# Convolution of an audio tower: each tap's three fp16 products stacked into two on 128 rows

## The chip, the cores and the metric

The kernel runs on one core of one Trainium2 chip. The metric is the device time of one execution in microseconds. "The span" is the time from the first to the last instruction of the profiled execution.

## The reference

The input x is 64 sequences of 256 steps with 80 channels. The first layer joins five neighbouring steps (a convolution of 5 taps), followed by relu and a normalisation with statistics over all sequences and steps:

```python
g = x[:, idx, :].reshape(B, 252, 5 * 80)          # B = 64, idx = five neighbouring steps
y = relu(jnp.einsum('blk,ok->blo', g, W) + b)      # W is 128 x 400
h = (y - mean(y, (0, 1))) * rsqrt(var(y, (0, 1)) + EPS) * gamma + beta
h = h + softmax_attention(layernorm(h))            # 8 heads, band bonus
h = top2_expert_ffn(h)                             # 8 experts of 256
h = h + linear_attention(h)                        # 8 heads, values of 64
out = causal_attention_and_gated_experts(h)        # 8 experts of 512
```

(The four lines behind the first layer are shortened to their names; residual and layer normalisations are left out.)

## The kernel before

All sequences are worked in 32 pairs. The kernel has two parts. The first, the convolution stage, goes over all 32 pairs and writes relu(y) to a scratch in memory (`y_scratch`), since the normalisation needs the statistics over everything. The second part then runs the four later layers pair by pair in an order written out by hand in strings (`PE_START`, `PE_ROUND` and so on); the change doesn't touch it, and it takes most of the time.

To get fp32 accuracy from fp16 products, every operand is split into a high part (its fp16 rounding) and a low part (the rest, in fp16). A product is then three: high by high, low by high, high by low (`mm3`, L1315 to L1317). In the convolution stage this is, for pair (k, u), k from 0 to 15 and u 0 or 1:

- SP loads the pair's input into one of four slots `x_in`, steps on partitions, 4 tiles of 80 channels (`load_x`, L452). A slot is loaded again when the pair four before has been transposed, which is two rounds k ahead of its use.
- TensorE transposes four tiles, so that the 80 channels lie on partitions, into PSUM bank `pf` (`turn_input`, L1329).
- ScalarE casts them to `xf_hi` (L724), VectorE subtracts to make `xf_lo` (L924). Rows 80 to 127 of both are zero, from two memsets of GpSimd at the start (L602, L603).
- TensorE makes 5 taps x 3 products of 504 columns into `pa0` (`taps`), the taps being shifted views of the same input.
- ScalarE applies bias and relu (`relu`, L731), SP stores the result (L456), VectorE takes its statistics (L930).

TensorE's order is: transpose (k, 1), products (k, 0), transpose (k+1, 0), products (k, 1). Between these, all weights of the kernel are fetched in nine pieces, the first with the convolution's weights, the others of 1826 columns each, and split in the same way: a cast on ScalarE (`high_of_piece`, L717) and a subtraction on VectorE (`low_of_piece`, L914). Pieces 1 and 2 are split in rounds 0 and 1, the others in rounds 3, 5, 7, 9, 11 and 13.

GpSimd at the start makes the identity for the transposes, signals `ident_built`, then adds a start value to each of the semaphores of the second part (`from_start`, one instruction each), and then builds the constants of that part (L612, L597), until `consts_built`. A memset or select of these is followed by a wait for its own end (`const`).

## Time and profile before

| | |
|---|---|
| median of 3 runs | 4110.01 us (4109.32 to 4114.44) |
| the profiled execution | 4117.0 us, span 4115.3 us |
| TensorE matmul busy | 3969.7 us, 96% |
| VectorE | 3329.8 us, 81% |
| ScalarE | 2840.7 us, 69% |
| GpSimd | 2549.7 us, 62% |
| mean granted clock of TensorE | 0.994 |

Busy shares are averages over the whole span, of which the convolution stage is about the first 126 us. In timelines, a row gives a start, a duration, the engine (PE TensorE, PEld its weight loads, DVE VectorE, ACT ScalarE, POOL GpSimd, SPq the queue that issues loads and stores), the line of the kernel and what is written from what; "[x <-y]" is the idle time before it and what ended it. A matmul's duration includes its way through the array, so that successive ones overlap; their spacing is read from the starts.

### The profile page before, as it was taken

What the parts mean: (1) busy time and instruction counts of PE and PEld (TensorE: products, weight loads), DVE (VectorE), ACT (ScalarE), POOL (GpSimd) and SP (SyncE); (2) the same over time, 40 slices, a digit from 0 to 9 for tenths busy, and PEclk for the clock granted to TensorE, in tenths of its full rate; (3) what the DMA queues carried; (4) which work ended last, traced back from release to release, by engine and by line L of the source; (5) the groups of instructions that cost most, each with busy time, mean ns of one, the idle gap of its engine ahead of it and who ended that gap; (6) DMA issues with size and microseconds to landing.
All of it is one profiled execution on the core that took longest, in us unless ns stands there. A gap on an engine that the chain in (4) does not pass through costs nothing.

```text
span 4115.3 us, 104222 instructions
## 1 busy us (share of the span) xinstructions
PE 3969.7 (96%) x40901; PEld 2888.2 (70%) x40901; DVE 3329.8 (81%) x9263; ACT 2840.7 (69%) x4857; POOL 2549.7 (62%) x2496
## 2 busy tenths in 40 slices
PE   9889999999999999999999999999999999999988
PEld 4457677777767777777777777777777777777766
DVE  4478888888888888888888888888888888888866
ACT  4347777777777777777777677777767777777744
POOL 2246666666666666666666666666666666666646
PEclk9999999999999999999999999999999999999989
DMA  6111110001111010111101011110001111001100
GB/s 183 46 29 29 32 32 27 22 17 32 32 32 32 20 28 17 32 32 32 32 17 30 18 32 32 32 32 17 22 27 32 32 32 31 17 19 29 30 16 6
DMA packets 137273, 127.63 MB, mean 31 GB/s; under 512 B 29008, under 2 KB 135568, under 8 KB 136784
## 3 DMA queue, kind: packets, MB, share of 16 engines
q1 hardware_dynamic: 136784, 120.97, 10.2%
q8 instruction: 324, 5.31, 0.5%
q14 instruction: 165, 1.35, 0.1%
HBM read 71.12 MB, written 49.55 MB: 29 GB/s over the span
## 4 chain that ended last, share of the span: by engine, by line
PE 70%; DVE 20%; DMA 3%; SPq 2%; issue 2%; ACT 2%; POOL 1%; DVEq 0%; ACTq 0%
PE pf L1315 12%; PE pf L1317 11%; PE pf L1316 11%; PE pa L1568 9%; DVE h L1299 4%; PE pa L1460 3%; PE pa L1361 3%; DVE hid_hi L1285 3%; PE pa L1315 3%; PE pa L1317 3%; PE pa L1316 3%; PE pa L1549 3%; PE pa L1446 3%; DVE row_max L1247 2%; SPq L510 2%
## 5 line engine op out<-in xcount | busy, mean ns | idle before, releaser
L701 POOL TENSOR_TENSOR hid_lo<-hid,hid_hi 128x504 f16<-128x504 f32 x1536 | 1789.2, 1179 | 889.5 <-DVE hid_hi L1285 888.6
L897 ACT ACTIVATE hid<-pf,vec 128x504 f32<-128x504 f32 x1536 | 1025.2, 678 | 505.8 <-PE pf L1317 454.1
L1315 PE MATMUL pf<-w_hi,hid_hi 128*126 128x128 f16 x6144 | 1147.2, 225 | 42.4 <-DVE h L1299 38.3
L1317 PE MATMUL pf<-w_hi,hid_lo 128*126 128x128 f16 x6144 | 1121.9, 221 | 0.0
L1316 PE MATMUL pf<-w_lo,hid_hi 128*126 128x128 f16 x6144 | 1121.5, 221 | 0.0
L1315 PEld LDWEIGHTS pf<-w_hi,hid_hi 128*126 128x126 f16 x6144 | 843.5, 137 | 197.8 <-DVE h L1299 106.1
L1285 DVE CAST hid_hi<-hid 128x504 f16<-128x504 f32 x1536 | 799.1, 540 | 87.4 <-ACT hid L897 87.0
L1316 PEld LDWEIGHTS pf<-w_lo,hid_hi 128*126 128x126 f16 x6144 | 845.4, 138 | 30.3
L1317 PEld LDWEIGHTS pf<-w_hi,hid_lo 128*126 128x126 f16 x6144 | 847.4, 138 | 0.0
L1299 DVE SCALAR_TENSOR_TENSOR h<-pf,gates,h 126x128 f32<-126x128 f32 x2048 | 572.8, 342 | 52.7 <-PE pf L1317 52.5
L665 POOL TENSOR_TENSOR pt<-pt,band 126x262 f32<-126x262 f32 x512 | 358.6, 716 | 373.0 <-ACT pt L803 372.9
L1315 PE MATMUL pf<-xf_hi,w_hi 128*128 128x504 f16 x1536 | 579.2, 377 | 2.3 <-DVE xf_lo L1269 1.1
L1317 PE MATMUL pf<-xf_hi,w_lo 128*128 128x504 f16 x1536 | 577.9, 376 | 0.0
L1316 PE MATMUL pf<-xf_lo,w_hi 128*128 128x504 f16 x1536 | 577.8, 376 | 0.0
L1568 PE MATMUL pa<-v,pt 126*126 126x65 f32 x3072 | 391.4, 278 | 1.5 <-DVE o L1184 1.4
L1568 PEld LDWEIGHTS pa<-v,pt 126*126 126x126 f32 x3072 | 365.0, 193 | 18.4 <-issue 18.3
L803 ACT ACTIVATE pt<-pa 126x504 f32<-126x504 f32 x512 | 278.4, 589 | 139.0 <-PE pa L1446 138.0
L1092 DVE TENSOR_REDUCE minus_max<-pa 126x2 f16<-126x504 f32 x512 | 329.6, 682 | 19.1 <-PE pa L1422 15.9
L897 ACT ACT_TABLE_LOAD x247 | 316.9, 1283 | 4.4
L1317 PEld LDWEIGHTS pf<-xf_hi,w_lo 128*128 128x128 f16 x1536 | 150.0, 98 | 177.5 <-issue 1.3
L1175 DVE TENSOR_SCALAR den<-pa 126x4 f32<-126x4 f32 x256 | 40.9, 160 | 252.9 <-PE pa L1568 251.2
L1194 DVE TENSOR_TENSOR pt<-pa,causal 126x504 f32<-126x504 f32 x256 | 173.3, 677 | 64.2 <-PE pa L1549 62.7
(215 smaller groups left out, 7431.0 us busy)
## 6 DMA issues: line engine op xcount, KB each, us to landing
qk_spread<-terms SPq DMA_DIRECT2D x224, 126.0 KB, 2.6
qk_spread<-terms SPq DMA_DIRECT2D x192, 63.0 KB, 2.3
y_scratch<-hid SPq DMA_DIRECT2D x32, 252.0 KB, 2.1
y_in<-y_scratch SPq DMA_DIRECT2D x32, 252.0 KB, 3.2
terms<-qk_hi SPq DMA_DIRECT2D x32, 252.0 KB, 2.3
terms<-qk_lo SPq DMA_DIRECT2D x32, 252.0 KB, 2.4
qk_spread<-terms SPq DMA_DIRECT2D x32, 252.0 KB
terms<-ot_hi SPq DMA_DIRECT2D x32, 252.0 KB, 2.4
```

The lines of the kernel that those rows point to most:

```text
L665: nc.gpsimd.tensor_tensor(strip, strip, band[0:TILE], ALU.mult).then_inc(S0["p_band"], 1)
L701: nc.gpsimd.tensor_tensor(hid_lo[:, c % 8], hid[:, c % HIDS], hid_hi[:, c % 8], ALU.subtract).then_inc(hid_lo_done[c % 2], 1)
L803: nc.scalar.activation(pt[0][0:TILE, i % 8], pa0[0:TILE, i % 2, 0:TOK], ACT.Exp, scale=HEAD ** -0.5).then_inc(S0["p_exp"], 1)
L897: nc.scalar.activation(hid[:, c % HIDS], pf[:, c % 2, 0:TOK], func, bias=vec[:, bias:bias + 1]).then_inc(F["hid_ready"], 1)
L1092: nc.vector.tensor_reduce(minus_max[0:TILE, 2 * b:2 * b + 2, hd // 2, 64 * (hd % 2) + MAX_ROW], pa0[0:TILE, i % 3, 0:TOK].rearrange("p (t ...
L1194: nc.vector.tensor_tensor(pt[1][0:TILE, i % 4].rearrange("p (t q) -> p t q", t=4), pa1[0:TILE, 0, 0:TOK].rearrange("p (t q) -> p t q", t=4 ...
L1285: nc.vector.tensor_copy(hid_hi[:, c % 8], hid[:, c % HIDS]).then_inc(F["hid_hi_done"], 1)
L1299: last = nc.vector.scalar_tensor_tensor(h[0:TILE, i], pf[0:TILE, 2, i * D:(i + 1) * D], gates[0:TILE, kind, i, e:e + 1], h[0:TILE, i], ALU ...
L1315: nc.tensor.matmul(out, ah, bh, start=start, stop=False, skip_group_check=skip)
L1316: nc.tensor.matmul(out, ah, bl, start=False, stop=False, skip_group_check=skip)
L1317: return nc.tensor.matmul(out, al, bh, start=False, stop=stop, skip_group_check=skip)
L1568: last = nc.tensor.matmul(pa1[0:TILE, 1, first:first + wide], factors[:, cols(blk)], v1[0:TILE, 2 * b + kt, hd], start=(t == 0), stop=(t = ...
```

## The change

Each tap's three products become two. The three terms are stacked on the 128 partitions. 80 channels x 3 terms are 240 rows, which fit in 2 x 128 = 256:

- The product `x_low_high` by `w_hi`: rows 0 to 63 the low parts of channels 0 to 63, rows 64 to 79 the high parts of channels 64 to 79, rows 80 to 127 those of channels 0 to 47, all against high weights.
- The product `x_high_low` by `w_lo`: rows 0 to 31 the high parts of channels 48 to 79, rows 32 to 95 those of channels 0 to 63, rows 96 to 111 the low parts of channels 64 to 79, and 16 rows against zero weights. `w_lo` holds low weights in rows 16 to 95 and high weights in rows 0 to 15 and 96 to 111, so that every channel gets its three terms once.

For this each tile's 80 channels are written 2.2 times in a row in `x_in` (`PERIODS` = 176 elements): the load fills 80, and GpSimd copies 80 and 16 more (`double`). Two sets of four transposes then take columns 0 to 127 and 48 to 175 of each tile, into `pf` and `pa1`. ScalarE casts both, VectorE subtracts on rows 0 to 63 of the one and 96 to 127 of the other. Per pair this is 10 products for 15, 8 transposes for 4, two casts for one, two subtractions for one, and two copies on GpSimd. The convolution's weights come by five loads in place of one, and are cast and subtracted by three engines' instructions in place of two.

The subtractions of the other eight weight pieces move from VectorE to GpSimd, in two halves of 913 columns, one round later. GpSimd's constants are dealt out over rounds 0 to 12, each behind the doublings of the round. The memsets of `xf_hi` and `xf_lo` are gone. The increments of the semaphores keep their place, which now is ahead of the first doubling.

The core of the diff:

```diff
...
+LOW_ROWS, SECOND, HIGH_ROWS = 64, 48, 96
+PERIODS = SECOND + 128
+TAP_LOADS = 5
...
             def load_x(k, u):
...
-                sp.wait_ge(T["x_turned"], n(k * 2 + u - 3))
+                sp.wait_ge(T["x_turned"], n((k * 2 + u - 3) * 2))
...
-            load_piece(0)
+            load_taps()
...
-            const(nc.gpsimd.memset(xf_hi[:], 0.0))
-            const(nc.gpsimd.memset(xf_lo[:], 0.0))
             pool.sem_inc(ident_built, 1)
             for s in from_start:
                 pool.sem_inc(s, START)
             pool.sem_inc(started, 1)
...
+            def double(k, u):
+
+                slot = k % 2 * 2 + u
+                tiles = x_in[slot].rearrange("p (t c) -> p t c", t=TILES)
+                pool.wait_ge(x_loaded[slot], n.plain((k // 2 + 1) * 32))
+                nc.gpsimd.tensor_copy(tiles[:, :, CHANNELS:2 * CHANNELS], tiles[:, :, 0:CHANNELS])
+                nc.gpsimd.tensor_copy(tiles[:, :, 2 * CHANNELS:PERIODS],
+                                      tiles[:, :, 0:PERIODS - 2 * CHANNELS]).then_inc(T["x_doubled"], 1)
+
+            def low_of_half_piece(i, half):
+                c = half_piece(i, half)
+                if half == 0:
+                    pool.wait_ge(w_hi_done, i + 1)
+                first = half * (PIECE // 2)
+                low = nc.gpsimd.tensor_tensor(w_lo[:, c], staging[i % 2][:, first:first + PIECE // 2], w_hi[:, c],
+                                              ALU.subtract)
+                if half == 1:
+                    low.then_inc(w_lo_done, 1)
+
+            def constants(k):
+                if k == 0:
+                    const(nc.gpsimd.memset(ident16[:], 0.0))
+                    keep(ident16[:], 0, [[-1, 128]], 1, 1.0, ALU.not_equal)
+                elif k == 1:
+                    const(nc.gpsimd.memset(qk16[0][:], 0.0))
+                elif k == 2:
+                    const(nc.gpsimd.memset(qk16[1][:], 0.0))
+                elif k in (3, 4):
+                    row = (MAX_ROW, 64 + MAX_ROW)[k - 3]
+                    keep(k16[0].rearrange("p g t -> p (g t)"), -row, [[0, GROUPS * TOK]], 1, 1.0, ALU.not_equal)
...
+            double(0, 0)
+            double(0, 1)
+            for k in range(PAIRS // 2 - 1):
+                i = piece_split_at(k - 1) if k else None
+                double(k + 1, 0)
+                if i is not None:
+                    low_of_half_piece(i, 0)
+                double(k + 1, 1)
+                if i is not None:
+                    low_of_half_piece(i, 1)
+                constants(k)
             pool.sem_inc(consts_built, 1)
...
-                act.wait_ge(T["x_turned"], n(p + 1))
+                act.wait_ge(T["x_turned"], n(2 * p + 1))
                 act.wait_ge(T["y_pre"], n(p - 1))
-                nc.scalar.copy(xf_hi[0:CHANNELS, u], pf[0:CHANNELS, u]).then_inc(T["x_hi_done"], 1)
+                nc.scalar.copy(x_low_high[:, u], pf[:, u]).then_inc(T["x_hi_done"], 1)
+                act.wait_ge(T["x_turned"], n(2 * p + 2))
+                nc.scalar.copy(x_high_low[:, u], pa1[:, u]).then_inc(T["x_hi_done"], 1)
...
-                dve.wait_ge(T["x_hi_done"], n(p + 1))
-                nc.vector.tensor_tensor(xf_lo[0:CHANNELS, u], pf[0:CHANNELS, u], xf_hi[0:CHANNELS, u],
-                                        ALU.subtract).then_inc(T["x_lo_done"], 1)
+                dve.wait_ge(T["x_hi_done"], n(2 * p + 1))
+                nc.vector.tensor_tensor(x_low_high[0:LOW_ROWS, u], pf[0:LOW_ROWS, u], x_low_high[0:LOW_ROWS, u],
+                                        ALU.subtract)
+                dve.wait_ge(T["x_hi_done"], n(2 * p + 2))
+                nc.vector.tensor_tensor(x_high_low[HIGH_ROWS:128, u], pa1[HIGH_ROWS:128, u],
+                                        x_high_low[HIGH_ROWS:128, u], ALU.subtract).then_inc(T["x_lo_done"], 1)
...
-                if piece_split_at(k) is not None:
-                    low_of_piece(piece_split_at(k))
...
-                pe.wait_ge(x_loaded[slot], n.plain((k // 2 + 1) * 32))
+                pe.wait_ge(T["x_doubled"], n(p + 1))
                 pe.wait_ge(T["x_lo_done"], n(p - 1))
-                for i in range(4):
-                    last = nc.tensor.transpose(pf[0:CHANNELS, u, i * 128:(i + 1) * 128],
-                                               x_in[slot][:, i * CHANNELS:(i + 1) * CHANNELS], ident[:])
-                last.then_inc(T["x_turned"], 1)
+                for bank, first in ((pf, 0), (pa1, SECOND)):
+                    for i in range(TILES):
+                        at = i * PERIODS + first
+                        last = nc.tensor.transpose(bank[:, u, i * 128:(i + 1) * 128], x_in[slot][:, at:at + 128],
+                                                   ident[:])
+                    last.then_inc(T["x_turned"], 1)
...
                 for c in range(TAPS):
-                    xs = [v[:, u, :].rearrange("p (b l) -> p b l", b=2)[:, :, c:c + SEQ]
-                          for v in (xf_hi, xf_lo)]
-                    last = mm3(pa0[:, u, 0:TOK].rearrange("p (b l) -> p b l", b=2), W("tok", c * D, D),
-                               xs, c == 0, c == TAPS - 1)
+                    for x, w in ((x_low_high, w_hi), (x_high_low, w_lo)):
+                        last = nc.tensor.matmul(out, w[:, c * D:(c + 1) * D],
+                                                x[:, u, :].rearrange("p (b l) -> p b l", b=2)[:, :, c:c + SEQ],
+                                                start=c == 0 and w is w_hi, stop=c == TAPS - 1 and w is w_lo)
                 last.then_inc(T["y_pre"], 1)
...
```

## Rows read from the trace of the kernel before

**Rows 1.** Busy time by stretch, middle of the stage: length, engines, clock, DMA share, GB/s.

```profile
...
50.00:75.00 25.00, 25.00 (x133) 13.15 (x131) 12.84 (x16) 11.26 (x16) 0.00 (x0) 1.00 0.61 186
...
```

**Rows 2.** Timeline of one pair: start us, us, engine, line, what.

```profile
...
17.59 0.60 PE L1329 MATMUL pf<-ident,pt 128*80 128x128 f32 x4
...
18.03 0.38 PE L1315 MATMUL pa<-xf_hi,w_hi 128*128 128x504 f16 x1
...
21.23 0.60 PE L1329 MATMUL pf<-ident,pt 128*80 128x128 f32 x4
...
```

**Rows 3.** Groups by line from 13 to 126.3 us: busy, mean, idle before.

```profile
...
L930 DVE BATCH_NORM_STATS2 bn_part<-hid 128x6 f32<-128x504 f32 x31 | 21.2, 684 | 49.1 <-ACT hid L731 49.0
L731 ACT ACTIVATE hid<-pa,vec 128x504 f32<-128x504 f32 x31 | 21.1, 680 | 62.3 <-PE pa L1317 62.3
L924 DVE TENSOR_TENSOR xf_lo<-pf,xf_hi 80x512 f16<-80x512 f32 x31 | 20.8, 670 | 5.4 <-ACT xf_hi L724 5.4
...
L724 ACT CAST xf_hi<-pf 80x512 f16<-80x512 f32 x31 | 17.7, 570 | 5.6 <-DMA rows<-in_rows 5.6
...
```

**Rows 4.** Timeline of the start of the execution.

```profile
...
1.34 1.93 SPq L452 DMA_DIRECT2D pt<-in_x  x4
...
3.15 0.95 POOL L603 MEMSET xf_lo<- 128x1024 f16 x1
...
5.63 1.90 PE L1329 MATMUL pf<-ident,pt 128*80 128x128 f32 x8 [5.63 <-DVE w_lo L914]
...
11.65 0.61 PE L1317 MATMUL pa<-xf_hi,w_lo 128*128 128x504 f16 x1
...
12.07 0.41 PE L1315 MATMUL pa<-xf_hi,w_hi 128*128 128x504 f16 x1
...
13.38 0.60 PE L1329 MATMUL pf<-ident,pt 128*80 128x128 f32 x4
...
14.49 0.20 POOL L612 MEMSET ident<- 128x128 f16 x1 [10.39 <-issue]
...
14.62 1.72 ACT L717 CAST w_hi<-o 128x1826 f16<-128x1826 f32 x1
...
16.37 2.06 DVE L914 TENSOR_TENSOR w_lo<-o,w_hi 128x1826 f16<-128x1826 f32 x1 [0.81 <-ACT w_hi L717]
...
```

**Rows 5.** Timeline, last product of the convolution.

```profile
...
125.97 0.38 PE L1317 MATMUL pa<-xf_hi,w_lo 128*128 128x504 f16 x1
...
```

**Rows 6.** Timeline of TensorE later on, around eight transposes.

```profile
...
426.99 0.60 PE L1392 MATMUL pa<-ident,pt 128*126 128x128 f32 x4
...
427.86 0.38 PE L1315 MATMUL pf<-xf_hi,w_hi 128*128 128x504 f16 x1
...
```

**Rows 7.** Groups by line and shape on GpSimd, whole execution.

```profile
...
L701 POOL TENSOR_TENSOR hid_lo<-hid,hid_hi 128x504 f16<-128x504 f32 x1536 | 1789.2, 1179 | 889.5 <-DVE hid_hi L1285 888.6
...
L690 POOL TENSOR_TENSOR o<-v 126x1024 f32<-126x1024 f32 x32 | 64.0, 1999 | 2.1 <-ACT v L856 2.1
...
L677 POOL COPY h<-h 126x512 f32<-126x512 f32 x32 | 19.5, 608 | 3.0 <-DVE h L1299 3.0
L612 POOL MEMSET qk_spread<- 128x6048 f16 x1 | 5.1, 5137 | 0.1
...
```

**Rows 8.** Busy time by stretch, granted clock (PEclk) after TensorE stood.

```profile
...
132.00:134.00 2.00, 1.44 (x6) 1.14 (x7) 0.31 (x1) 0.27 (x1) 0.00 (x0) 0.50 0.03 9
138.00:140.00 2.00, 2.00 (x12) 1.17 (x11) 0.00 (x0) 0.96 (x3) 0.44 (x1) 0.90 0.35 56
192.00:194.00 2.00, 1.02 (x5) 0.96 (x6) 0.00 (x0) 0.92 (x3) 0.00 (x0) 0.75 0.00 0
196.00:198.00 2.00, 2.00 (x19) 1.42 (x18) 0.61 (x4) 0.28 (x2) 0.00 (x0) 0.89 0.04 8
...
```

**Rows 9.** Timeline of TensorE, the resumptions after it stood.

```profile
...
132.56 1.09 PE L1392 MATMUL pa<-ident,pt 128*126 128x128 f32 x4 [6.22 <-DVE pt L1060]
...
192.98 1.10 PE L1361 MATMUL pa<-ident,xn 126*128 126x126 f32 x4 [2.04 <-ACT xn L763]
...
```

More of the change, by code:

```diff
@@ L55, in piece, with half_piece @@
     return slice(TAPS * D + (i - 1) * PIECE, TAPS * D + i * PIECE)
+def half_piece(i, half):
+    first = piece(i).start
+    return slice(first + half * (PIECE // 2), first + (half + 1) * (PIECE // 2))
 def piece_split_at(k):
@@ L314, in program @@
         xf_lo = sb("xf_lo", [128, 2, 512], F16)
+        x_low_high, x_high_low = xf_hi, xf_lo
         gates_all = sb("gates", [128, 2, TILES * EXPERTS])
@@ L380, in program @@
         y_tile = (hid[:, 0], hid[:, 1])
-        x_in = [pt[0][:, i] for i in range(4)]
+        pt0_flat = pt[0][:].rearrange("p c t -> p (c t)")
+        x_in = [pt0_flat[:, i * TILES * PERIODS:(i + 1) * TILES * PERIODS] for i in range(4)]
         z = pt[0][:, 0]
@@ L410, in program @@
         spread_sent = [sem("spread_sent0"), sem("spread_sent1")]
-        T = {name: sem(name) for name in "x_turned x_hi_done x_lo_done y_pre y_ready y_stats".split()}
+        T = {name: sem(name) for name in "x_doubled x_turned x_hi_done x_lo_done y_pre y_ready y_stats".split()}
         both = ("ln_stats ln_aggr var_ready rstd_ready shift_ready xn_ready turned hi_ready lo_ready q_proj k_proj "
@@ L607, in _ @@
             pool.sem_inc(started, 1)
-            for view, value in ((ident16[:], 0.0), (qk16[0][:], 0.0), (qk16[1][:], 0.0),
-                                (band[:], float(np.exp(np.float32(0.1)))), (causal[:], 1.0), (causal_add[:], 0.0),
-                                (earlier[:], 1.0), (minus_half[:], -0.5), (v0[:], 1.0),
-                                (minus_max[:], 0.0), (gate_terms[:], 0.0), (b2[:], 0.0)):
-                const(nc.gpsimd.memset(view, value))
-            keep(ident16[:], 0, [[-1, 128]], 1, 1.0, ALU.not_equal)
@@ L616, in _ @@
-            for row in (MAX_ROW, 64 + MAX_ROW):
-                keep(k16[0].rearrange("p g t -> p (g t)"), -row, [[0, GROUPS * TOK]], 1, 1.0, ALU.not_equal)
-            keep(band[:], BAND, [[-5, 2], [1, BAND_WIDTH]], -1, 1.0)
-            keep(band[:], BAND, [[5, 2], [-1, BAND_WIDTH]], 1, 1.0)
-            keep(causal[:], 0, [[1, TILE]], -1, 0.0)
-            for t in (0, 2):
-                keep(causal_add[:, t, :], 0, [[-1, TILE]], 1, -1e30)
-            keep(earlier[:], -1, [[1, EXPERTS], [-1, EXPERTS]], 0, 0.0)
+            def double(k, u):
[5 more added lines that the diff above has]
+                                      tiles[:, :, 0:PERIODS - 2 * CHANNELS]).then_inc(T["x_doubled"], 1)
@@ new lines, in low_of_half_piece @@
+            def low_of_half_piece(i, half):
[18 more added lines that the diff above has]
+                    keep(k16[0].rearrange("p g t -> p (g t)"), -row, [[0, GROUPS * TOK]], 1, 1.0, ALU.not_equal)
+                elif k == 5:
+                    const(nc.gpsimd.memset(band[:], float(np.exp(np.float32(0.1)))))
+                    keep(band[:], BAND, [[-5, 2], [1, BAND_WIDTH]], -1, 1.0)
+                    keep(band[:], BAND, [[5, 2], [-1, BAND_WIDTH]], 1, 1.0)
+                elif k == 6:
+                    const(nc.gpsimd.memset(causal[:], 1.0))
+                    keep(causal[:], 0, [[1, TILE]], -1, 0.0)
+                elif k == 7:
+                    const(nc.gpsimd.memset(causal_add[:], 0.0))
+                    for t in (0, 2):
+                        keep(causal_add[:, t, :], 0, [[-1, TILE]], 1, -1e30)
+                elif k == 8:
+                    const(nc.gpsimd.memset(earlier[:], 1.0))
+                    keep(earlier[:], -1, [[1, EXPERTS], [-1, EXPERTS]], 0, 0.0)
+                    const(nc.gpsimd.memset(minus_half[:], -0.5))
+                elif k == 9:
+                    const(nc.gpsimd.memset(v0[:], 1.0))
+                elif k == 10:
+                    const(nc.gpsimd.memset(minus_max[:], 0.0))
+                elif k == 11:
+                    const(nc.gpsimd.memset(gate_terms[:], 0.0))
+                elif k == 12:
+                    const(nc.gpsimd.memset(b2[:], 0.0))
@@ L625, in _ @@
+            double(0, 0)
[9 more added lines that the diff above has]
+                constants(k)
             pool.sem_inc(consts_built, 1)
-            pool.wait_ge(bn_step, 4)
+            pool.wait_ge(bn_step, 5)
```

47 lines of the change are left out of this document (32 added, 15 removed).

## The prediction

> **What bounds the kernel now.** I read the timeline of the first 38 us first, because the diff touches only the convolution stage. After it, the same code runs on the same data, so the change can only move the point at which that stage ends. Then I read the busy time by stretch: in the middle of the stage TensorE is busy in all of 25.00 us while VectorE and ScalarE are busy about half and GpSimd not at all [rows 1]. The reader is to see that the stage is TensorE's alone. The timeline of one pair gives its beat: four transposes take 0.44 us from the start of the first to the start of the first product, fifteen products of 504 columns fill the rest, and the next pair's transposes start 3.64 us after these [rows 2]. So one product is (3.64 - 0.44) / 15 = 0.213 us. What the others do per pair comes from the groups by line: ScalarE one copy of 0.570 and one relu of 0.680, VectorE one subtraction of 0.670 and one statistic of 0.684 [rows 3]. Then the start: GpSimd stands from the end of a memset (3.15 + 0.95 = 4.10) until 14.49 with 10.39 us of "issue", the increments of all the later semaphores, and TensorE doesn't wait for it: its first transposes start at 5.63, the transposes of the third pair at 13.38 [rows 4]. The last product of the stage starts at 125.97 and so ends its turn at 126.2 [rows 5]. Check: from 13.38 there are 31 x 15 products and 30 sets of transposes, 31 x 3.20 + 30 x 0.44 = 112.4, which gives 125.8; 0.4 us is a late start of one pair. Every microsecond taken from this chain ends the kernel earlier, unless another queue takes its place.
>
> **TensorE, per pair.** Five of fifteen products go: -5 x 0.213 = -1.07. Four transposes come: the trace has no eight of 128 columns in this stage, but later eight of fp32 with 126 and 128 columns run back to back, starting at 426.99, and the next product starts at 427.86: 0.87 us for eight [rows 6]. The added four cost 0.43 to 0.44, and a pair takes 2.13 + 0.87 = 3.01 instead of 3.64. Both ends of the unknown: 0.109 each by that row; 0.14 each if these weight loads of 128 columns cannot be hidden here, which makes the pair 3.25. I take the row, as it is the same operation. Over 31 x 2.13 + 30 x 0.87 = 92.4 us this replaces 112.4: -20.0 us, the most the change can bring.
>
> **ScalarE and VectorE.** ScalarE gets a second copy of 0.57 per pair, VectorE a second subtraction of 0.67, and loses the 2.06 us weight subtractions [rows 3, 4]. For two pairs ScalarE then has 4 x 0.57 + 2 x 0.68 = 3.64, with a weight cast of 1.72 in eight of the rounds [rows 4] 5.36, and VectorE 4 x 0.67 + 2 x 0.68 = 4.05, against TensorE's 6.02. Both lie under it. In a round without a cast an input is split 3.1 us after TensorE began to turn it (relu, statistic and two subtractions, 0.68 + 0.68 + 1.34, and handovers), and its products are wanted after 0.87 + 2.13 + 0.87 = 3.9. Cost nothing, up to 1 us over the stage if the casts push one late.
>
> **Start.** Four more loads of weights lie on SP's queue ahead of the inputs, at 1.93 / 4 = 0.48 each: 1.9 us; with a short copy behind the subtraction (under 0.5) the first weights, for which TensorE waited until 5.63 before, would be ready near 8 [rows 4]. That would cost some 2.4 us, but it is covered by something longer. The first doubling stands on GpSimd's queue behind the semaphore increments. Its two memsets (1.9 us) are removed, so it is reached at 2.1 + 10.4 = 12.5. A doubling is a copy of 320 and one of 64 elements; the nearest row is a copy of 512 in 0.608 [rows 7], by elements 0.38 and 0.1, with gaps 0.6 us (0.5 to 1.0). TensorE's first transpose moves from 5.63 to 13.3. It begins at the slow pace: before, the products still followed 0.42 apart from 11.65 to 12.07 and 0.21 soon after, that is the slow pace held for 6.5 us after its first work [rows 4]; other resumptions took some 3.4 us (below). Two sets of eight transposes at 0.22 end at 16.8, the ten products of the first pair take 2.1 at the full pace and 3.6 if that comes only 6.5 us after 13.3. The third pair's transposes start at 18.9 to 20.4; I take 19.7 in place of 13.38. That is +6.3 us, less the 0.4 us of lateness that is not repeated.
>
> **GpSimd as the feeder.** It now has, per round of two pairs, 2 doublings (1.2), the two halves of a weight part in eight rounds, and one portion of constants. A half is 913 elements with two inputs: by the row of 504 elements in 1.179, 2.14; by that of 1024 in 1.999, 1.78 [rows 7]. I take 1.98. Two memsets stay long, 5.14 for 6048 elements [rows 7] and by the same rate 3.4 for 4032, and they fall in rounds 1 and 2 together with weight parts 1 and 2. Step by step, with A the start of the third pair's transposes: relu, two copies and the cast of part 1 on ScalarE end at A + 3.9; half 2.0, doubling 0.6, half 2.0, memset 3.5; doubling 0.6, half 2.0, doubling 0.6, half 2.0, memset 5.2; doubling 0.6 = A + 23.1. TensorE wants that doubling (the ninth pair) at A + 6 x 3.01 = A + 18.1. It stands for 5.1 us, of which about 0.5 two pairs earlier. The ends are 3.8 (halves of 1.78, doublings of 0.5) and 7.4 (2.14 and 1.0). Later rounds have at most 1.2 + 4.0 + 1.9 in a round with a part and little in the next, against 12.04 for both, so it does not recur; all parts are done a round before the end.
>
> The stall has a second price. After TensorE stood 6.2 us (to 132.56) and 2.04 us (to 192.98) [rows 9], the granted clock fell to 0.50, 1.2 in place of 2.4 GHz: 0.50 in 132 to 134 and back near 139, 0.75 in 192 to 194 and 0.89 in 196 to 198 [rows 8]. Some 6.5 and 3.4 us at half pace lose 3.2 and 1.7 us. The stall here lies between; I take 2.0.
>
> On one weight part, VectorE's row has 2.06 us [rows 4] and GpSimd's rows give 2 x 1.98. The Trainium skill, GPSIMD Engine Reference, section 4.1, puts elementwise work on VectorE, as GpSimd is about half as fast with two inputs, which speaks against this move; the trace agrees. By its section 3.1, about 2.6 cycles per element, and its clock of 1.2 GHz a half would be 1.98 us, an estimate by that page with which the sum would be the same.
>
> **Sum.** New end of the stage: 19.7 + 92.4 + 5.1 + 2.0 = 119.2, against 126.2: -7.0 us. The profiled execution has a span of 4115.3 and took 4117.0; the median of the runs is 4110.0, 7 below it, and I take the same 7.0 from it: **4103.0 us**. About 0.2%, 8.2 us, is what a measurement can tell from no change.
>
> **Rivals.**
> GpSimd never falls behind: if its memsets and halves overlap the loads better than in my chain, the stall and the clock loss go, and the gain is 14.1, 4096. For it: GpSimd did nothing in the middle of the stage before [rows 1]. Against: two memsets and four halves stand ahead of the ninth doubling in program order.
> A dearer step: transposes at 0.14 (+7.5, though a longer beat takes 1.5 off the stall), doublings of 1.0 (+2), or a copy late on ScalarE in cast rounds. The gain shrinks to 0 to 4: 4108.
> Slower: GpSimd becomes the feeder that sets the pace. A half at p us adds 4 (p - 1.98) to the first stall, and from about 2.5 on also stalls in the six later rounds with a part. By an estimate the gain is gone at 3.3 and at 4.0 the stage ends 10 us later than before, 4120. For it: GpSimd's rows vary and DMA is busy (0.61 of the engines in the middle [rows 1]). Against: 3.3 us would be 3.6 ns per element, and the two rows give 2.0 and 2.3 [rows 7].
> The clock: were the half pace to persist through the stage, each pair would take 6.0 and the time would be some 90 us longer, 4200; it decides from 3 pairs more at half pace. Against: with transposes in every pair the products kept 0.213 through the stage, at a granted clock of 1.00 [rows 1, 2]. The Trainium skill, TensorE: Matmul & The Clock Gate, Part 4, says that transposes do not count as work for the clock as matmuls do; by that the growth of their share from 12% to 29% of a pair would favour this rival.
>
> **How the numbers follow.** Likeliest, one stall with gain 4 to 10 us: 0.58, own range 4100 to 4106. No stall: 0.12. Dearer step: 0.20. GpSimd paces: 0.07. Clock: 0.03. Faster by over 0.2%: 0.4 of the likeliest and all of the no-stall case, 0.36; slower: most of the last two, 0.08; within: 0.56. Range 4096 (no stall) to 4109 (dearer step's end).
>
> **What would show it.** The stage's last product near 119; 3.01 us between transposes of successive pairs; transposes first at 13.3; TensorE waiting about 5 us for a GpSimd copy near 43, with the granted clock at 0.50 after it; halves near 2.0. Wrong would be: no wait for GpSimd there, waits in every second round, or a beat of 3.25.

## The result and the profile after

Six runs each gave a median of 4095.1 us for the changed kernel (4092.9 to 4098.9) and 4109.3 for the one before, a ratio of 0.9966 (95% interval 0.9953 to 0.9979): 14.2 us faster, where 7.0 were forecast, and 0.9 us outside the range. Over more runs the medians are 4095.9 (25 runs, mean 4096.4, standard error 0.6) and 4110.0 (133 runs made beside the experiments, mean 4110.2, error 0.2); the means differ by 13.8. The profiled execution of the changed kernel has a span of 4091.2; it is one of its fastest, as the one of before, 4115.3, is one of its slowest, so their difference of 24 us must not be read as the gain.

The middle of the stage, busy time by stretch: GpSimd is busy for 15.94 of 25 us where it was idle [rows 1], VectorE and ScalarE have gone from 12.8 and 11.3 to 17.

```profile
...
50.00:75.00 25.00, 25.00 (x152) 15.68 (x151) 17.07 (x25) 17.13 (x29) 15.94 (x29) 1.00 0.73 222
...
```

One pair on TensorE: eight transposes from 22.84 to the product at 23.71, 0.87 us, and the next pair 3.00 us after this one, where it was 3.64 [rows 2].

```profile
...
22.84 0.60 PE L1413 MATMUL pf<-ident,pt 128*128 128x128 f32 x4
23.28 0.60 PE L1413 MATMUL pa<-ident,pt 128*128 128x128 f32 x4
23.71 0.38 PE L1424 MATMUL pa<-xf_hi,w_hi 128*128 128x504 f16 x1
...
25.84 0.60 PE L1413 MATMUL pf<-ident,pt 128*128 128x128 f32 x4
...
```

Groups by line, beside [rows 3]: the second cast is L799, the second subtraction L1008, the doubling L635 and L636, the halves of the weight parts L644.

```profile
...
L1008 DVE TENSOR_TENSOR xf_lo<-pa,xf_lo 32x512 f16<-32x512 f32 x32 | 22.3, 697 | 0.6
...
L1005 DVE TENSOR_TENSOR xf_hi<-pf,xf_hi 64x512 f16<-64x512 f32 x32 | 21.8, 683 | 12.5 <-ACT xf_hi L797 11.5
...
L799 ACT CAST xf_lo<-pa 128x512 f16<-128x512 f32 x32 | 19.3, 602 | 0.5 <-PE pa L1413 0.2
L797 ACT CAST xf_hi<-pf 128x512 f16<-128x512 f32 x32 | 18.6, 582 | 12.5 <-PE pf L1413 12.5
...
L644 POOL TENSOR_TENSOR w_lo<-o,w_hi 128x913 f16<-128x913 f32 x8 | 15.4, 1926 | 8.1 <-ACT w_hi L790 8.1
L635 POOL COPY pt<-pt 128x320 f32<-128x320 f32 x32 | 14.4, 451 | 29.1 <-DMA pt<-in_x 18.3 <-issue 10.4
...
L636 POOL COPY pt<-pt 128x64 f32<-128x64 f32 x32 | 7.6, 237 | 0.0
...
```

The start, beside [rows 4]. The first doubling stands behind the same 10.4 us of increments, TensorE's transposes begin at 13.45, the products change from 0.42 to 0.21 apart between 18.15 and 18.77, and the third pair's transposes begin at 19.84. The point at which the pace doubles is not the same in every execution: in three further profiles of the changed kernel the third pair begins at 19.04, 19.18 and 19.04, and in two of the kernel before at 14.45 and 14.34 instead of 13.38.

```profile
...
12.57 0.45 POOL L635 COPY pt<-pt 128x320 f32<-128x320 f32 x1 [10.41 <-issue]
...
13.45 1.08 PE L1413 MATMUL pf<-ident,pt 128*128 128x128 f32 x4 [13.45 <-POOL pt L636]
...
18.15 0.57 PE L1424 MATMUL pa<-xf_lo,w_lo 128*128 128x504 f16 x1
...
18.56 0.38 PE L1424 MATMUL pa<-xf_hi,w_hi 128*128 128x504 f16 x1
...
19.84 0.60 PE L1413 MATMUL pf<-ident,pt 128*128 128x128 f32 x4
...
```

The stage's last product, beside [rows 5]:

```profile
...
117.61 0.38 PE L1424 MATMUL pa<-xf_lo,w_lo 128*128 128x504 f16 x1
...
```

TensorE's one wait inside the stage, and the granted clock behind it (stretch, length, busy times of five engines, clock, DMA):

```profile
...
41.74 0.66 PE L1413 MATMUL pf<-ident,pt 128*128 128x128 f32 x4 [3.63 <-POOL pt L636]
...
```

```profile
...
43.00:44.00 1.00, 1.00 (x4) 0.36 (x3) 0.92 (x2) 0.88 (x3) 1.00 (x1) 0.50 0.00 0
45.00:46.00 1.00, 1.00 (x4) 0.41 (x3) 0.00 (x0) 0.34 (x1) 0.57 (x1) 0.58 0.00 0
46.00:47.00 1.00, 1.00 (x9) 0.76 (x7) 0.00 (x0) 0.32 (x1) 1.00 (x1) 1.00 0.00 0
...
```

And what GpSimd did until then, in its timeline: half, doubling, half, memset, twice over, then the doubling that TensorE waits for, which ends at 41.7.

```profile
...
23.38 1.92 POOL L644 TENSOR_TENSOR w_lo<-o,w_hi 128x913 f16<-128x913 f32 x1 [4.25 <-ACT w_hi L790]
...
25.83 1.92 POOL L644 TENSOR_TENSOR w_lo<-o,w_hi 128x913 f16<-128x913 f32 x1
27.68 3.46 POOL L654 MEMSET qk_spread<- 128x4032 f16 x1
...
31.79 1.80 POOL L644 TENSOR_TENSOR w_lo<-v,w_hi 128x913 f16<-128x913 f32 x1
...
34.12 1.81 POOL L644 TENSOR_TENSOR w_lo<-v,w_hi 128x913 f16<-128x913 f32 x1
35.86 5.14 POOL L656 MEMSET qk_spread<- 128x6048 f16 x1
41.06 0.45 POOL L635 COPY pt<-pt 128x320 f32<-128x320 f32 x1
41.45 0.24 POOL L636 COPY pt<-pt 128x64 f32<-128x64 f32 x1
...
```

The first instruction of the second part is VectorE's scaling of the first pair that comes back from memory. In the kernel before and in the changed one:

```profile
...
131.77 0.54 DVE L1060 TENSOR_SCALAR pt<-y_in,bn_scale,bn_shift 128x504 f32<-128x504 f32 x1 [1.53 <-DMA y_in<-y_scratch]
...
```

```profile
...
123.50 0.54 DVE L1142 TENSOR_SCALAR pt<-y_in,bn_scale,bn_shift 128x504 f32<-128x504 f32 x1 [1.61 <-DMA y_in<-y_scratch]
...
```

So the stage gives 8.3 us in these two profiles. From the third pair's transposes to the last product it takes 97.8 us here and 97.5 to 97.8 in the three others of the changed kernel; what differs from one to the next is the pace at the start, told above. In three profiles of the kernel before this instruction starts at 131.8 to 132.4, in four of the changed one at 122.3 to 123.5: 9.4 us between the means. Below, "the rest" of a kernel is its mean time less the start of this instruction in its profiles. It is 4110.2 - 132.2 = 3978.0 before and 4096.4 - 122.7 = 3973.7 after. That 4.3 us (standard error about 0.8) is in no term of the prediction, and most of the experiments are about it.

### The profile page after: what moved, and what is told of

It reads as the page before. It is cut to its first block, busy times and chain, and to the rows that moved or that the text cites. A ratio compares the mean times of both kernels' runs of the same rounds, so it can differ in the third digit from the quotient of the medians.

```text
span 4091.2 us, 104312 instructions
## 1 busy us (share of the span) xinstructions
PE 3940.0 (96%) x40869; PEld 2881.0 (70%) x40869; DVE 3334.2 (81%) x9289; ACT 2855.8 (70%) x4889; POOL 2597.5 (63%) x2574
## 3 DMA queue, kind: packets, MB, share of 16 engines
q8 instruction: 324, 5.31, 0.5%
## 4 chain that ended last, share of the span: by engine, by line
PE 70%; DVE 21%; issue 3%; DMA 2%; SPq 2%; ACT 2%; POOL 1%; POOLq 0%; DVEq 0%; ACTq 0%
PE pf L1397 13%; PE pf L1399 11%; PE pf L1398 11%; PE pa L1653 9%; DVE h L1381 4%; PE pa L1545 3%; PE pa L1446 3%; PE pa L1531 3%; PE pa L1634 3%; DVE hid_hi L1367 3%; PE pa L1397 2%; PE pa L1399 2%; PE pa L1398 2%; DVE row_max L1329 2%; SPq L534 1%
## 5 line engine op out<-in xcount | busy, mean ns | idle before, releaser
L1367 DVE CAST hid_hi<-hid 128x504 f16<-128x504 f32 x1536 | 788.7, 532 | 87.6 <-ACT hid L972 87.2
L1174 DVE TENSOR_REDUCE minus_max<-pa 126x2 f16<-126x504 f32 x512 | 329.0, 681 | 17.0 <-PE pa L1507 13.7
```

Source lines behind the costliest of these rows:

```text
L1174: nc.vector.tensor_reduce(minus_max[0:TILE, 2 * b:2 * b + 2, hd // 2, 64 * (hd % 2) + MAX_ROW], pa0[0:TILE, i % 3, 0:TOK].rearrange("p (t ...
L1367: nc.vector.tensor_copy(hid_hi[:, c % 8], hid[:, c % HIDS]).then_inc(F["hid_hi_done"], 1)
```

## Experiments: is the second part the same?

**The two kernels again (e1, e2).** No edit.

> The kernel before, unchanged, to see how far its second part varies by itself. Theory A (the second part is the same in both kernels, and the 6 us that the change gained beyond its stage are clock falls and jitter that differ from execution to execution): the first input of the second part is scaled at 131.8 us as before, and the times from there to the third pair, to the last pair and to the end differ by several us from the profile known so far; half-pace time outside 53.6 us. Theory B (the change shortens the second part by something fixed): these stretches repeat within 2 us, with the granted clock falling again near 152, 193 and 231 us. Ratio 1.000 in both.

> The changed kernel, unchanged. Both theories: the convolution's last product near 117.6 us and a first scaling of the second part near 123.5, 8.3 us before that of the kernel before. Theory A: over more runs the gain approaches the 8.3 us of the stage plus 1 to 3 us, ratio 0.9972 to 0.9980, and the stretch from first to third pair varies. Theory B: the gain stays at 14 us, ratio 0.9966, and the stretch from the first to the third pair is again 5 us shorter than in the kernel before.

Measured: 4109.8 (ratio 1.000, 0.9991 to 1.0009) and 4098.2 (0.9972, 0.9962 to 0.9982). The stretches do vary by chance: from the first scaling to the third pair's, 144.5 and 142.5 us before, 139.4 and 142.7 after. The three falls of the clock near 152, 193 and 231 us that made this stretch 5.1 us longer in the first pair of profiles did not all come back. Much of the spread lies in the end of the kernel, from the last pair's scaling on:

```profile
...
3773.00:4115.30 342.30, 311.48 (x3128) 233.73 (x3126) 249.09 (x674) 199.22 (x348) 199.88 (x180) 0.95 0.06 16
...
```

```profile
...
3758.50:4089.70 331.20, 301.07 (x3122) 224.25 (x3120) 247.64 (x672) 198.38 (x347) 200.17 (x180) 0.98 0.06 16
...
```

342.3 us at a mean granted clock of 0.95 in the kernel before, 331.2 at 0.98 in the changed kernel run again. Theory A holds for the spread of a single profile. On the gain these runs decide nothing: it is 11.6 us, and its interval, 7.4 to 15.6, holds both the 9.4 of the stage and the 14.

**The stage padded to its old length (e3).**

```diff
+            for _ in range(39):
+                nc.tensor.matmul(pf[:, 2, 0:TOK], w_hi[:, 0:D], x_low_high[:, 0, 0:TOK], start=True, stop=True)
             taps(PAIRS // 2 - 1, 1)
```

> The changed kernel with 39 further products of 504 columns (39 x 0.213 = 8.3 us) ahead of the last pair's, whose results nobody reads, so that the second part begins when it does in the kernel before. Theory A: the gain is gone, time within 2 us of the kernel before. Theory B, in the form that the second part is shorter because of what the change leaves (other code, other buffers, loads done earlier): 5 to 6 us of gain remain, about 4103.5. A third theory, that the second part meets a clock that depends on the point at which it begins: the clock falls again at 152, 193 and 231, and the gain is gone, as in A, but the stretch to the third pair repeats that of the kernel before to 0.5 us.

Measured: 4109.6 (1.0001, 0.9992 to 1.0010). The gain is gone, with the second part starting at 131.4. Theory A seemed shown. But read as a difference it is a miss: products of 8.3 us cost 13.7 against the pooled changed kernel, and the rest is 3979.0.

**The same products in the kernel before (e8).** The edit is the same with `xf_hi` for `x_low_high`.

> The kernel before with the same 39 further products ahead of the last pair's (8.3 us), results unread. Theory A (the second part is the same wherever it begins): 8.3 us slower, 4118 to 4119, ratio 1.0020. Theory P (the second part is some 4 us longer when it begins 8 us later, which would explain that the changed kernel gains 13 where its stage gains 8 to 9): 4122 to 4124.

Measured: 4116.4 (1.0014, 1.0005 to 1.0023), start at 140.1, rest 3976.5. Here they cost 6.5 us for 7.9 of stage. Theory P as put here fell, and the time is also 1.6 us under the 4118 of theory A.

**Half the padding, and both kernels once more (e9 to e11).** 19 products in place of 39; no edit in the other two.

> The kernel before once more, for a third profile of its second part. So far the stretch from the start of the last pair to the end took 341.3 and 338.1 us in the two profiles of this kernel, and 331 to 335 in those of all others. Theory A (chance): this profile lies anywhere from 331 to 341, as the time at half pace in it comes out; ratio 1.000. Theory P (a second part that begins at 132 us has a longer end): again 337 or more.

> The changed kernel once more, on the chip of the other three. Both theories: the convolution's last product at 116.5 to 118 us. Theory A: gain of 8 to 10 us. Theory P: gain of 12 to 14 us, 4096 to 4098.

> The changed kernel with 19 further products (4.05 us) ahead of the last pair's, results unread: half of the way back to the start of the second part in the kernel before. If time follows the start of the second part one for one, 4.0 us over the changed kernel on this chip. If the second part is some 4 us shorter when it begins early, it is either still so here (4.0 us over the changed kernel) or not (8 us over it).

Measured on one chip: 4110.0 (1.0006), 4095.9 (0.9969, 0.9956 to 0.9981) and 4105.3 (0.9992, 0.9983 to 1.0000). In e9 the stretch from the last pair to the end took 335.1 us, so theory P's 337 or more did not come. The changed kernel is again 12 to 14 us faster; that this is not chance rests on all 25 of its runs (13.8, error 0.7, against 9.4) more than on these five. 4.05 us of products cost 9.4.

**Padding without products (e13, e14), products where the second part begins early (e15), the changed kernel again (e16).** The edit of e13; e14 has 104, e15 is e7 below with the 39 products of e3.

```diff
             for s in from_start:
                 pool.sem_inc(s, START)
+            for _ in range(52):
+                pool.sem_inc(const_done, 1)
+            steps[0] += 52
```

> The changed kernel with 52 further increments on GpSimd ahead of the first doubling (52 x 0.08 = 4.2 us), so that the stage begins and ends 4.2 us later without any further product. The second part begins at 127, as in the kernel with 19 further products, which was 9 us over the changed kernel where its stage was 4 longer. Theory P (the second part is 4 to 5 us longer if it begins at 127 or later): 8 us over the changed kernel, 4104 to 4105. Theory Q (the further products did it, ahead of the last pair): 4.2 us over it, 4100. Theory A (all of this is chance): between.

> The same with 104 further increments, 8.3 us. The second part begins at 131, as in the kernel before. Theory P: 13 us over the changed kernel, as the kernel before. Theory Q: 8.3 us over it, 4104 to 4105. Theory A: 8.3 plus what chance gives, 4102 to 4108.

> The version with the long memsets in free rounds and the increments dealt out, with 39 further products (8.3 us) ahead of the last pair's. Its second part begins at 121, earlier than in the changed kernel. It was 4086.4. Theory P: the second part is still the short one, 4094.7. Theory Q: the further products cost 12 to 13 us as they did in the changed kernel, 4099.

> The changed kernel on the chip of the other three, as what they are compared with: 4096 to 4098 in every theory.

Measured: 4101.5 (0.9983, 0.9974 to 0.9992), 4105.4 (0.9984, 0.9975 to 0.9993), 4100.0 (0.9980, 0.9971 to 0.9989), 4096.6 (0.9966). In the second of them the second part begins where it does in the kernel before:

```profile
...
132.07 0.54 DVE L1145 TENSOR_SCALAR pt<-y_in,bn_scale,bn_shift 128x504 f32<-128x504 f32 x1 [1.40 <-DMA y_in<-y_scratch]
...
```

and the kernel is still 5 us faster than that one, with a rest of 3972.8. Over the changed kernel e14 begins its second part 9.4 us later and takes 8.5 us longer by the means, e13 3.9 later and 6.2 longer (error 1.4, between the theories). Theory P's 13 us for e14 is ruled out; within the errors a later beginning is passed on one for one. The 39 products cost 13.6 us also where the second part begins at 121 (rest 3980.8). So it seems to be something that products bring beside time.

**Instructions without time (e17, e18).** The kernels with the long rest all have more TensorE instructions ahead of the second part, whatever else differs.

```diff
             pe.wait_ge(ident_built, 1)
+            for _ in range(39):
+                nc.tensor.matmul(pf[0:8, 2, 0:8], ident[:, 0:8], ident[:, 0:8], start=True, stop=True)
```

> The changed kernel with 39 products of 8 by 8 elements on TensorE right after the identity is built, while it waits for the first doubling anyway (until 13.4 us); results unread. They cost no time in the stage. So far, time less the start of the second part was 3971 to 3976 in every kernel with 576 TensorE products and transposes in the stage, and 3976 to 3981 in every one with 595 or more (the kernel before among them), whatever else was changed. Theory S (the number of TensorE instructions ahead of the second part decides, for where its instruction stream stands): 4 to 5 us over the changed kernel, 4100 to 4102. Theory Q (full-size products near the end of the stage cost it): as the changed kernel, 4095 to 4097.

> The kernel before with 96 such products of 8 by 8 elements at the start. TensorE waited there until 5.63 us; by estimate they delay it by 0 to 4 us, which the profile's start of the second part will show. Theory S, if the stream repeats in blocks of 256 instructions (608 + 96 products with their weight loads are 256 more than 576): the second part is the short one, time less its start 3973, so 4105 to 4109 in all. Theory Q or chance: 3978 as before, 4110 to 4114.

In TensorE's timeline the fp32 products count as 78 instructions and end at 4.5 us, well inside the wait for the first doubling, and the second part begins as early as ever:

```profile
...
2.36 2.10 PE L1404 MATMUL pf<-ident 128*8 128x8 f32 x78 [2.36 <-POOLq L626]
13.31 1.09 PE L1415 MATMUL pf<-ident,pt 128*128 128x128 f32 x4 [8.86 <-issue]
...
```

```profile
...
122.68 0.54 DVE L1142 TENSOR_SCALAR pt<-y_in,bn_scale,bn_shift 128x504 f32<-128x504 f32 x1 [1.45 <-DMA y_in<-y_scratch]
...
```

Measured: 4101.7 (0.9980, 0.9971 to 0.9990), mean 4102.0 with error 0.9, 5.6 us over the changed kernel. So the kernel with these instructions, which cost no time in the stage, has a rest that is 5.6 us longer (error 1.1). The kernel before with 96 (192 instructions) took 4109.6 (0.9998) with a start at 135.3, delayed 3.1 us: the rest is 3974.5, 3.5 us shorter than before, in the direction of theory S, though the time is 0.6 us above its 4105 to 4109. But the fp32 products count double, so its own arithmetic of 256 was not tested by it, and most of the 3.5 us goes with the clock, as told behind the list. The whole list:

| kernel | TensorE products and transposes in the stage | start of second part | mean time | rest | mean granted clock |
|---|---|---|---|---|---|
| changed, 25 runs | 576 | 122.7 | 4096.4 | 3973.7 | 0.9952 |
| e4, e5, e6, e7 | 576 | 123.4, 117.0, 117.8, 112.8 | 4099.3, 4089.4, 4091.6, 4086.4 | 3975.9, 3972.4, 3973.8, 3973.6 | 0.9951, 0.9964, 0.9958, 0.9960 |
| e12, e13, e14 | 576 | 112.9, 126.6, 132.1 | 4083.8, 4102.6, 4104.9 | 3970.9, 3976.0, 3972.8 | 0.9960, 0.9945, 0.9953 |
| e11, 19 more | 595 | 127.2 | 4104.9 | 3977.7 | 0.9952 |
| before, 133 runs | 608 | 132.2 | 4110.2 | 3978.0 | 0.9952 |
| e3, e15, 39 more | 615 | 131.4, 121.0 | 4110.4, 4101.8 | 3979.0, 3980.8 | 0.9947, 0.9948 |
| e8, before and 39 more | 647 | 140.1 | 4116.6 | 3976.5 | 0.9958 |
| e17, 78 tiny ones | 654 | 122.7 | 4102.0 | 3979.3 | 0.9942 |
| e18, before and 192 tiny | 800 | 135.3 | 4109.8 | 3974.5 | 0.9959 |

A mean has an error of 0.6 to 1.6 (before 0.2), a start comes from one profile and is good to 0.6. The rest does not simply grow with the count: e8 lies between the groups and e18 inside the first.

Part of this is the clock. A granted clock that is 0.001 lower over the whole kernel is 4.1 us more lost at half pace. By that estimate e8 and e18 are short because their clock fell less, and of e17's 5.6 us some 4.0 go with its lower clock and 1.6 (error about 1) do not. The kernel before and the changed one have the same mean, 0.9952, but the changed one's includes the 1.7 us lost behind its stall; so about 1.7 of the 4.3 us come from a clock that fell less in its second part, and 2.6 do not. Why the clock falls more in one kernel than in another is not shown.

The other share can be seen where no profile has a fall of the clock. From the scaling of the 25th pair to that of the 29th the eleven profiles with 576 products and transposes take 480.1 to 481.6 us and the nine with more take 482.4 to 483.7, at a clock of 1.00 in all. This stretch was picked afterwards, as the one that parts them best; from the 9th pair to the last, where no fall is either, the means are 2771.4 and 2773.2 and the groups overlap. The stretch in the kernel before, in the changed one, in e14 (begins late, no further products) and in e17 (begins early, tiny products), length first, then TensorE's busy time:

```profile
...
2929.35:3413.05 483.70, 471.32 (x5015) 349.12 (x5014) 408.26 (x1150) 350.89 (x601) 314.83 (x308) 1.00 0.10 27
...
```

```profile
...
2913.51:3394.37 480.86, 471.07 (x5015) 349.17 (x5014) 406.28 (x1150) 350.85 (x601) 315.41 (x308) 1.00 0.10 28
...
```

```profile
...
2924.45:3405.41 480.96, 471.09 (x5015) 349.17 (x5014) 406.58 (x1149) 351.15 (x601) 315.72 (x308) 1.00 0.10 28
...
```

```profile
...
2918.78:3401.78 483.00, 471.27 (x5015) 349.15 (x5014) 406.62 (x1149) 350.86 (x601) 315.39 (x308) 1.00 0.10 27
...
```

The work is the same and TensorE stands longer in it: 12.4 and 11.7 us against 9.8 and 9.9. What is shown is that TensorE instructions ahead change the length of the second part, by 5.6 us in e17 and by about 2 us where the clock stays at 1.00. Why is not shown. The program is written out in full and its instructions are fetched while it runs (page of the changed kernel):

```profile
...
q8 instruction: 324, 5.31, 0.5%
...
```

5.31 MB in 324 packets is 16.4 KB each. The Trainium skill, Runtime: NRT & Kernel Launch, section Instruction fetch mechanics, says that an engine's instruction memory is refilled in blocks of 16 KiB, which agrees. Where those blocks fall does shift with the instructions ahead: counted from the 25th pair's scaling, the next packet of this queue starts after 6.9 to 7.6 us in all eleven profiles with 576, after 5.5 with 595, 4.4 or 4.5 in the kernel before, 4.0 with 615, and 1.3, 1.1 and 0.8 with 647, 654 and 800; GpSimd's further increments in e13 and e14 do not move it. That this makes TensorE stand longer is argued, and no run tested it.

## Experiments on the stage

**Weight low parts left on VectorE (e4).**

```diff
-                if i is not None:
-                    low_of_half_piece(i, 0)
                 double(k + 1, 1)
-                if i is not None:
-                    low_of_half_piece(i, 1)
...
                 low_of_input(k + 1, 0)
+                if piece_split_at(k) is not None:
+                    low_of_piece(piece_split_at(k))
                 stats(k, 1)
```

> The changed kernel with the low parts of the eight weight pieces left on VectorE, where they were before; GpSimd keeps the doublings and the constants. If the chain on GpSimd (four halves, two memsets) is what TensorE waits for at 41.7 us, that wait of 3.6 us and the half pace behind it (1.7 us) go, as 7.5 us less stand ahead of the ninth doubling. Against that, VectorE has 4 x 0.69 + 2 x 0.68 + 2.06 = 6.2 us in the rounds with a part, over TensorE's 6.0, and splits the input late: some tenths to 1.5 us in each of eight rounds. Theory C (the wait on GpSimd costs the stage 5.3 us): the stage ends 1 to 4 us earlier than 117.6. Rival (VectorE's place in line costs more): it ends up to 3 us later, with waits of TensorE for xf_lo in each round with a part.

Measured: 4097.4 (0.9975, 0.9964 to 0.9985), the stage's last product at 117.5 as in the changed kernel. Both mechanisms are there and cancel: from the third pair's transposes to the last product the stage takes 97.8 us, as in the changed kernel, where e5 below, which has neither wait, takes 92.2. TensorE's waits to 118 us (what waits, for what, total, times, longest): the GpSimd wait at 41.7 is gone, the waits for VectorE's split input have come.

```profile
...
PE pf L1417 <- POOL pt L636: 13.5, 1, 13.5
PE pa L1428 <- DVE xf_lo L1010: 4.1, 7, 0.6
...
```

**Order of the constants (e5).**

```diff
-                constants(k)
+                constants((0, 5, 8, 1, 6, 2, 7, 3, 9, 4, 11, 10, 12)[k] if k < 13 else k)
```

> The changed kernel with GpSimd's constants in another order over the same rounds: the two long memsets (3.46 and 5.14 us) stand in rounds 3 and 5, which have no weight part, and short constants in rounds 1 and 2. Theory C (chain on GpSimd): 7.5 us less stand ahead of the ninth doubling, TensorE does not wait at 41.7 us and its clock does not fall there, so the stage ends 3.6 + 1.7 = 5.3 us earlier, near 112.3. A new wait of up to 1 us in round 5 is possible (1.2 + 5.1 in 6.0 us). Rival (something else than the order held TensorE, the load of inputs or the cast): the wait stays over 2 us. For the whole kernel the theory that only the start of the second part counts gives 5.3 us under the changed kernel, 4091 to 4093; the theory that the second part is shorter the earlier it begins gives 8 us, 4089.

Measured: 4090.5 (0.9949, 0.9935 to 0.9963). The only wait left up to 112 us is the start, and the last product begins at 111.2. From the third pair's transposes to it the stage takes 92.2 us for 97.5 to 97.8 in the changed kernel, so the stall and its half pace cost 5.3 to 5.6 us, for 5.3 expected. Between the two theories of the whole kernel the time doesn't decide: the median is just under the one's 4091 to 4093, the mean, 4089.4, is at the other's 4089.

```profile
...
PE pf L1413 <- POOL pt L636: 13.5, 1, 13.5
...
```

**Increments dealt out (e6), and both (e7).** The loop over `from_start` is cut into a part per round.

```diff
-            for s in from_start:
-                pool.sem_inc(s, START)
-            pool.sem_inc(started, 1)
...
+                for s in later_increments(k):
+                    pool.sem_inc(s, START)
                 constants(k)
+            pool.sem_inc(started, 1)
             pool.sem_inc(consts_built, 1)
```

> The changed kernel with the increments of the later semaphores (10.4 us on GpSimd, ahead of the first doubling) dealt out: 40 after round 0's doublings, 15 each in rounds 3, 5, 7, 9 and 11, the rest in 13. TensorE's first transpose moves from 13.4 us to about 8, where the convolution's weights are ready (w_lo_done). Theory: what the start costs is passed on in full, 5 us, since the chain of the first weight part starts with the third pair and moves too: stage end near 112.5. Rival: the chain on GpSimd swallows it, as round 0 now holds 40 increments of 0.08 = 3.2 us and the cast of part 1 waits for its load, so that the wait near 41 us grows: gain under 3 us.

> Both of the other two edits together: long memsets in rounds 3 and 5, increments dealt out. If the two costs are separate, they add: stage end 117.6 - 5.3 - 5.0 = 107.3, time 10 us under the changed kernel, near 4086, ratio to the kernel before 0.994 to 0.995. Rival: loads take over (pieces and inputs in 99 instead of 104 us; DMA share was 0.73), gain of 6 us.

Measured: 4092.8 (0.9953, 0.9940 to 0.9965) and 4086.4 (0.9940, 0.9928 to 0.9953). Alone, the start moves from 13.45 to 7.91 and the stall moves along unchanged, 3.64 us at 36.2:

```profile
...
7.91 1.08 PE L1421 MATMUL pf<-ident,pt 128*128 128x128 f32 x4 [7.91 <-POOL pt L633]
...
36.23 0.66 PE L1421 MATMUL pf<-ident,pt 128*128 128x128 f32 x4 [3.64 <-POOL pt L633]
...
```

The last products begin at 112.1 and 107.0. Over the mean of the changed kernel's four profiles, 116.9, that is 4.8 and 9.9 us earlier, and e5 alone is 5.7; 4.8 and 5.7 make 10.5, so the two costs are nearly separate. Of e6's 5 us in the stage, 3 to 5 are seen in the time, and e7's 4086.4 is the forecast of 4086.

**Two waits moved (e12)**, on top of e7:

```diff
-            pe.wait_ge(w_lo_done, 1)
...
             turn_input(0, 0)
+            pe.wait_ge(w_lo_done, 1)
...
-            act.wait_ge(small_loaded, 32)
...
                 high_of_input(k, 1)
+                if k == 0:
+                    act.wait_ge(small_loaded, 32)
                 relu(k, 0)
```

> The version with the long memsets in free rounds and the increments dealt out, and two waits moved: TensorE waits for the convolution's weights behind its first transposes and not ahead of them, and ScalarE waits for the small inputs ahead of the first relu and not ahead of the second pair's casts. In the profile of that version TensorE's first transpose was held to 8.07 us by the weights while the doubled input was there at 7.4, and ScalarE's cast waited to 13.11 for the rows. Expected 1.5 us less on the start by the first (8.07 to 6.9 and two sets of transposes ahead of the weights) and up to 1 us by the second: 4084 to 4085, ratio 0.9937. Rival: the loads behind these bind, no gain, 4086.4.

Measured: 4083.9 (0.9941, 0.9927 to 0.9955), the fastest version, 26 us under the kernel before. Its last product begins at 107.2, no earlier than without the edit (the first doubling held TensorE to 7.90), so the stage expectation missed: the 2.5 us between the two are in the rest, within two or three of its errors, and that the time hit 4084 to 4085 is luck.

## Why the prediction missed

**TensorE's pair, right.** 3.01 forecast, 3.00 measured, by 0.109 us for each of eight transposes. The worry that wide weight loads would show had no ground, and neither had the rival of the clock: with transposes at 29% of a pair the granted clock was 1.00 from 50 to 75 us. In the sum 31 x 2.13 + 30 x 0.87 is 92.1 and not 92.4; the row that it stands for, e5's, is 92.2.

**ScalarE and VectorE, right.** Costs 0.58, 0.60, 0.68 and 0.70; no wait of TensorE on them in the changed kernel.

**Start, right in this profile, about 1 us too dear over all.** First transpose at 13.3 forecast and 13.45 measured, third pair 19.7 and 19.84. But the pace doubles sooner or later by chance: three further profiles have the third pair near 19.1, and two of the kernel before have it near 14.4 where 13.38 was read. The +6.3 us is 5.2 us between the means of the profiles.

**GpSimd as the feeder, right in mechanism and place, 1.5 us large in size.** Forecast 5.1 us near 43, of which 0.5 earlier; measured 3.63 at 41.74. The chain took 21.9 us for 23.1: halves of 1.80 and 1.92 for 1.98, doublings of 0.59 for 0.6, and a cast that was over 0.3 sooner. What the Trainium skill, GPSIMD Engine Reference, section 4.1, says against the move (about half as fast) holds, 3.7 us for a part against 2.06. In e4 the stage takes as long with the parts on VectorE, so with this order of the constants the move gains nothing; with e5's order it does.

**The half pace behind the stall, right.** 2.0 forecast; 3.4 us at half pace, from 42.4 to 45.8, lose 1.7.

**Stage in all.** Last product done at 119.2 forecast, 117.8 measured: 8.4 us for 7.0, nearly all of it the size of the GpSimd stall. Over all profiles the stage gives 9.4: stall and half pace cost 5.3 to 5.6 and not 7.1, and the start does most of what is left.

**The failed step** is in the first paragraph of the prediction: that after the stage "the same code runs on the same data, so the change can only move the point at which that stage ends". The second part was put at nothing, and it became 4.3 us shorter. The change takes 32 TensorE instructions and their weight loads out of the stage. e17 shows that such instructions matter without costing time where they stand: with 78 more the rest was 5.6 us longer. By the clock means some 2.6 of the 4.3 us are of this kind and 1.7 are a clock that fell less, whose cause stays open. With 9.4 from the stage this makes the 13.8. By the stage alone, 9.4 us, the time would have been near 4100.7, inside the range; the second part carried it out. The rival with 4096 came nearest in time for a wrong reason: the stall it denied is in the profile, so its 0.12 was not what happened.

The range had no term for the second part, though the runs of the kernel before alone went from 4109.3 to 4114.4, and its lower end rested on the stage alone. The chance of 0.56 for a change within 0.2% followed from this.

## What to carry to other kernels

In this kernel, written out in full, the length of a part depended on the number of instructions in front of it. A local edit worth 0.2% should be read from a marker inside the program as well as from its total, the mean granted clock of the runs should be compared before a difference in the total is explained, and the range for the total needs some 5 us in 4000 for both. When work is moved to an idle engine, add up that engine's queue in program order to the instruction that feeds the critical engine: long memsets beside new work in the same round cost 5 us here, and another order of the same instructions gave it back (e5). One-time work (125 semaphore increments, 10.4 us) is free only until something on the path is queued behind it.

## What the runs showed of the hardware

GpSimd's doubling takes 0.45 us for 320 elements, but 1.79 when VectorE subtracts a weight part with two inputs in the same memory (e4's timeline): the copy that began at 68.51 ended at 70.30, just behind VectorE's 67.92 + 2.06 = 69.98.

```profile
...
65.50 0.45 POOL L635 COPY pt<-pt 128x320 f32<-128x320 f32 x1 [0.64 <-DMA pt<-in_x]
...
67.92 2.06 DVE L985 TENSOR_TENSOR w_lo<-o,w_hi 128x1826 f16<-128x1826 f32 x1 [0.47 <-ACT w_hi L786]
...
68.51 1.79 POOL L635 COPY pt<-pt 128x320 f32<-128x320 f32 x1 [2.38 <-DMA pt<-in_x]
...
```

Of the 32 copies in e4 seven took 0.90 to 1.90 us, each beside one of these eight subtractions, and the median is 0.453. The Trainium skill, GPSIMD Engine Reference, section 1, says that GpSimd shares its memory interfaces with VectorE and contends with instructions of two such inputs; the trace agrees. VectorE's splits of the input read one operand from PSUM, and beside them the copies kept 0.45. So a weight part on VectorE costs GpSimd time as well. The other surprise is that TensorE instructions that cost nothing where they stand change a later part.
